# The order of three product groups in the keys behind the burst of a fused attention kernel

**Profile.** One profiled execution on the slowest core, in us unless ns is written; L12 is line 12 of the kernel. 1 busy time (PEld: TensorE's weight loads), 2 busy tenths in 40 slices (PEclk: granted clock), 3 DMA queues, 4 the chain that ended last, 5 costly groups with the idle time before them and its releaser, 6 DMA issues.

```text
span 1619.9 us, 59515 instructions
## 1 busy us (share of the span) xinstructions
PE 1578.2 (97%) x22566; PEld 918.3 (57%) x22566; DVE 1356.4 (84%) x2476; ACT 962.2 (59%) x2009; POOL 1387.8 (86%) x1429
## 2 busy tenths in 40 slices
PE   8899999999999999999999999999999999999993
PEld 3555555555555555555555555555555555555551
DVE  7678888888888888888888888888888888888887
ACT  5455665665665665665665665665665665665654
POOL 4668988988988988988988988988988988888867
PEclk9999999999999999999999999999999999999996
DMA  6756766766766767766767766766767767667652
GB/s 227 187 136 183 203 161 194 200 161 197 200 161 197 200 158 200 199 159 200 199 158 201 197 160 201 198 159 202 195 159 204 193 162 204 193 160 205 160 146 77
DMA packets 388653, 293.72 MB, mean 181 GB/s; under 512 B 296854, under 2 KB 296854, under 8 KB 388380
## 3 DMA queue, kind: packets, MB, share of 16 engines
q1 hardware_dynamic: 345936, 223.54, 51.8%
q10 hardware_dynamic: 42444, 66.37, 13.1%
HBM read 155.46 MB, written 67.24 MB: 137 GB/s over the span
## 4 chain that ended last, share of the span: by engine, by line
PE 93%; POOL 3%; DVE 2%; ACT 1%; issue 1%; DMA 0%; ACTq 0%; POOLq 0%; SPq 0%; DVEq 0%
PE ps_k L1321 8%; PE ps_q L1321 7%; PE ps_v L1321 7%; PE ps_y L1420 7%; PE ps_q L1327 7%; PE ps_k L1327 7%; PE ps_v L1327 7%; PE ps_y L1422 7%; PE ps_q L1336 7%; PE ps_k L1336 7%; PE ps_v L1336 7%; PE ps_y L1425 6%; PE ps_s L1375 6%; PE ps_o L1397 5%; DMA x_t<-in_xt 0%
## 5 line engine op out<-in xcount | busy, mean ns | idle before, releaser
L1115 ACT ACTIVATE q_sb<-ps_q,qk_back 128x512 f32<-128x512 f32 x127 | 87.6, 690 | 360.4 <-PE ps_q L1336 358.4
L486 POOL TENSOR_TENSOR o_sb<-o_sb,x 128x512 f32<-128x512 f32 x122 | 153.6, 1278 | 95.8 <-ACT o_sb L1066 95.6
L451 POOL TENSOR_TENSOR x_t<-x_t,mr_row 128x512 f32<-128x512 f32 x126 | 195.9, 1555 | 7.4 <-DMA mr_row<-x_d 5.2
L458 POOL TENSOR_TENSOR x_t<-x_t,mr_row 128x512 f32<-128x512 f32 x126 | 195.5, 1552 | 0.5
L739 DVE SCALAR_TENSOR_TENSOR x<-ps_y,y_back,bo_row 128x512 f32<-128x512 f32 x125 | 93.8, 750 | 99.4 <-PE ps_y L1425 99.3
L464 POOL TENSOR_TENSOR xT_lo<-x_t,xT_hi 128x512 f16<-128x512 f32 x127 | 163.2, 1285 | 6.3 <-ACT xT L1083 6.2
L1321 PE MATMUL ps_v<-wv_hi,xT_hi 128*128 128x512 f32 x508 | 162.5, 441 | 1.4 <-ACT v_tok L1122 1.4
L728 DVE STREAM_TRANSPOSE qT<-q_sb 128x512 f32<-128x512 f32 x128 | 134.5, 1051 | 34.0 <-ACT q_sb L1115 34.0
L474 POOL TENSOR_TENSOR x<-x,res 128x512 f32<-128x512 f32 x124 | 159.2, 1284 | 3.5 <-ACT x L1066 3.5
L1321 PE MATMUL ps_q<-wq_hi,xT_hi 128*128 128x512 f32 x508 | 161.9, 440 | 0.0
L1321 PE MATMUL ps_k<-wk_hi,xT_hi 128*128 128x512 f32 x508 | 158.1, 433 | 3.4 <-POOL xT_lo L464 1.7
(11 more groups left out here) (215 smaller groups left out, 3593.2 us busy)
## 6 DMA issues: line engine op xcount, KB each, us to landing
x_in<-in_xa SPq DMA_DIRECT2D x64, 512.0 KB, 6.4
x_t<-in_xt SPq DMA_DIRECT2D x64, 512.0 KB, 8.5
k_bd<-kT SPq DMA_DIRECT2D x512, 64.0 KB, 2.9
v_d<-v_tok ACTq DMA_DIRECT2D x128, 256.0 KB, 2.4
v_key<-v_d SPq DMA_DIRECT2D x128, 256.0 KB, 4.4
res<-in_xr SPq DMA_DIRECT2D x64, 512.0 KB, 5.5
p_bd<-pT ACTq DMA_DIRECT2D x500, 64.0 KB, 2.6
out<-o_sb SPq DMA_DIRECT2D x62, 512.0 KB, 7.3
```

The source lines that it names most:

```text
L451: nc.gpsimd.tensor_tensor(x_t[v % 2][:, j, :, :], x_t[v % 2][:, j, :, :], mr_row[v % 2][:, :, 0, j].unsqueeze(1).to_broadcast([P, EC, P]), ...
L458: nc.gpsimd.tensor_tensor(x_t[v % 2][:, j, :, :], x_t[v % 2][:, j, :, :], mr_row[v % 2][:, :, 1, j].unsqueeze(1).to_broadcast([P, EC, P]), ...
L486: nc.gpsimd.tensor_tensor(o_sb[:, v % 2, j, :], o_sb[:, v % 2, j, :], x1[:, v % 3, j, :], ALU.add).then_inc(out_done, 1)
```

**Starting point.**

| what | value |
|---|---|
| median of 3 runs | 1621.95 us (1621.78 to 1622.27) |
| the profiled execution's own time | 1621.66 us |
| its span | 1619.9 us |
| mean granted TensorE clock | 0.992 |
| TensorE products busy (PE) | 1578.2 us, 97% of the span, 22566 instructions |
| TensorE weight loads busy (PEld) | 918.3 us, 57% |
| VectorE (DVE) | 1356.4 us, 84% |
| ScalarE (ACT) | 962.2 us, 59% |
| GpSimd (POOL) | 1387.8 us, 86% |
| TensorE's share of the chain that ended last | 93% |

**Task.**

```python
x = layernorm(x0)                    # 8 x 2048 tokens of 512
q, k, v = x @ Wq.T + bq, x @ Wk.T + bk, x @ Wv.T + bv
q, k, v = split into 16 heads of 32
attn = softmax(einsum('nqhd,nkhd->nhqk', q, k) / sqrt(32))
out = einsum('nhql,nlhd->nqhd', attn, v)
x = x0 + layernorm(out @ Wo.T + bo)
# a second block, whose contribution is layer-normalized again, follows
```

**Change tried.** In `project`, for the keys of an even tile from t = 4 on, the four products of x's 16-bit copy are issued first, those of the high parts second, and those of x's low part last, as before. The first product that starts the sum in the bank is now one of the 16-bit copy. All other projections keep their order.

```diff
             def project(t, k, ps, w_hi, w_lo, w_16, ready):
                 x_hi, x_lo, x_16 = xT_hi[t % 2], xT_lo[t % 2], xT_16[t % 2]
                 n = order.index(k)
+                if t >= 4 and t % 2 == 0 and k == "k":
+                    for e in range(EC):
+                        nc.tensor.matmul(ps, x_16[:, e, :], w_lo[:, e, :], start=e == 0, stop=False)
+                    for e in range(EC):
+                        nc.tensor.matmul(ps, x_hi[:, e, :], w_hi[:, e, :], start=False, stop=False)
+                    for e in range(EC):
+                        mm = nc.tensor.matmul(ps, x_lo[:, e, :], w_16[:, e, :], start=False, stop=e == EC - 1)
+                    mm.then_inc(ready, 1)
+                    return
                 for e in range(EC):
```

**Estimate beforehand.** TensorE was taken to bound the kernel. Keys 0.09 us shorter per pair, 62 times, gave 5.6 us, lowered to 5.2 for a type change: 1616.8 us predicted, range 1614.5 to 1621.8 us.

**Effect.** Run time stayed within half a per cent, down by 0.3%.

The kernel after takes 1617.31 us in the median of 9 runs (1615.63 to 1617.87), the kernel before 1621.95 us in 9 runs on the same chips (1621.17 to 1623.36): a ratio of 0.997 with a 95% interval of 0.996 to 0.9979, or 4.64 us less. It lies in the forecast range of 1614.5 to 1621.8 us. The profiled execution has a span of 1615.6 us after 1619.9 us, at the same granted clock of 0.992.

The account below looks back on a forecast made before the run.

Parts of the forecast that it names:

- TensorE is busy throughout the pairs of tiles: Ten pairs of tiles: TensorE busy for all of 243.20 us, so time after the burst is paid in full per pair.
- One load, and no more, is exposed: High parts right behind the burst: one unhidden weight load makes four products cost 1.12 us, not 0.93, 0.19 us more.
- fixed drain of the burst: Behind the burst: 0.19 us is drain, not load; nothing won, 4.3 us lost, 1626.3 us; slower by over 0.2%: chance 0.07.
- The forecast for the keys of a pair: Even tiles' keys, t from 4 to 126: 2.77 us instead of 2.86, 0.09 us less, 62 times, 5.6 us.
- one more change between number types: New keys: a newly made type change may cost a few ns, so 5.6 us was lowered to 5.2 us.

**Why the prediction was right, and what it missed.**

The main cause of the 4.64 us (1621.95 to 1617.31 us) is that one weight load per pair is exposed on TensorE, the one right behind the burst of 256 small products, and the change puts the load of a 16-bit product there, 98 ns long, in place of the load of a high part, 188 ns long. (Each projection sums four products of the high parts, fp32r, four of x's 16-bit copy and four of x's low part, both fp16.)

**What bounds the kernel.** The forecast said that TensorE is busy throughout the pairs of tiles, so that its time is paid in full. It held: the usual distance from one burst to the next fell from 24.32 to 24.23 us, by the 0.09 us that the loads differ.

**One load, and no more, is exposed.** This was an inference from two numbers that agreed: a group of four high-part products costs 1.12 us behind the burst and 0.93 us elsewhere, and a load lasts 188 ns. The runs bear it out. With just one of the four products of the 16-bit copy moved to the front, the kernel took 1618.1 us against 1622.13 us, close to the whole gain, and the high parts behind that one product cost 0.93 us. With the burst split so that small products stand before the even queries as well, those queries' high parts went from 0.93 to 1.13 us. With the 16-bit copy first at both places, the split kernel got 9.7 us faster (1647.35 to 1637.63 us), twice what the change won at one. The reading that the 0.19 us was a fixed drain of the burst, the forecast's strongest way to a slower kernel, would have left the first group, four products of the 16-bit copy that cost 0.86 us elsewhere, at 0.86 + 0.19 = 1.05 us; it costs 0.97. Nor is it the semaphore waits ahead of the keys: the odd tile's keys have the same kinds of waits in the program and no burst before them, and in the kernel before their high parts (L1321) cost 0.93 us:

```profile
830.21 0.93 PE ps_k L1321 x4
```

Only two lengths of load were tried, though, and each comes with its own number type, so that length and type were not separated at this place.

The high part's load takes 188 ns and the 16-bit copy's 98 ns for the same 128x128 weights. The Trainium skill, "TensorE: Matmul & The Clock Gate", section "Weight-path perf modes — Fast Weight Load (FWL) and DoubleRow", says that the fast load is on for 128 weights of a type that is not FP32 and measures about twice as fast; by that rule the ratio of 188 to 98, 1.9, agrees, if the high parts count as FP32.

That the load is hidden elsewhere is seen in the groups of high parts at 0.93 us for four products, which leaves no room for a load of 188 ns ahead of each. The Trainium skill, "TensorE: Matmul & The Clock Gate", section "Step-by-step: what each phase is for", has TensorE pull a weight load ahead of the products in flight when their row groups don't conflict or when the load goes to the background weight buffer; the trace agrees in that loads start before the products of the group before have ended (a load of the queries started at 800.16 us and the last products of the keys began at 799.51 us and lasted 1.03 us, in the kernel before).

**The sum.** The forecast for the keys of a pair was 0.96 + 0.93 + 0.88 = 2.77 us in place of 2.86, 0.09 us less; times 62 that is 5.6 us, of which it took 5.2. Measured were 0.97 + 0.93 + 0.88 = 2.78 us. By these rounded rows that is 0.08 us less, or 5.0 us in 62 pairs; the distance between bursts is the finer measure and fell by 0.093 us (24.320 to 24.227), or 5.8 us in 62.

**What it missed.** It took 0.4 us off for one more change between number types. That cost does not show in the new keys: 0.93 and 0.88 us are what such groups cost elsewhere. The shortfall came from another place, so that the 5.2 us came nearer to the measured 4.64 than the 5.6 by luck. In a few pairs of the kernel after, the queries behind the new keys start late and pay for their own load. The chain of waits of such a pair in the kernel after (L1320, L1322 and L1324 are the keys' 16-bit copy, high parts and low part, L1330 the queries' high parts):

```profile
1207.66 0.97 PE ps_k L1320 x4
1208.63 0.93 PE ps_k L1322 x4
1209.56 0.88 PE ps_k L1324 x4
1210.44 1.13 PE ps_q L1330 x4
```

and its timeline at the queries' first loads, with the idle time of the load path before them:

```profile
1210.38 0.76 PEld L1330 LDWEIGHTS ps_q<-wq_hi,xT_hi 128*128 128x128 f32 x4 [0.43 <-issue]
```

The load began at 1210.38 us, when it was already needed, and the profile names no wait for it. The products ahead of it are long ones here, and still the group costs 1.13 us in place of 0.93, as much as behind the burst. That speaks for the unhidden load as what costs, and against something peculiar to small products. After the first pair the kernel before has 5 such pairs, in which the queries' high parts take 1.02 to 1.06 us; the kernel after has 6 at 1.12 to 1.15 us. By the distances between bursts, 6 pairs are long in either kernel, by 0.11 to 0.13 us each before and by 0.19 to 0.22 after, 0.5 us more in all. Another 0.6 us is lost in the first pair. In the kernel before, where L1336 is the keys' low part and L1321 the queries' high parts, it reads:

```profile
69.62 0.86 PE ps_k L1336 x4
70.48 1.06 PE ps_q L1321 x4
```

and in the kernel after:

```profile
69.61 0.88 PE ps_k L1324 x4
70.49 0.60 issue
71.09 1.09 PE ps_q L1330 x4
```

The keys started there at 67.71 us against 67.62, ended at the same time for all that, and then the queries came 0.6 us later; the next pair's scores start at 89.89 us against 89.25. Together, 60 x 0.093 = 5.6 us less by the usual distance of the pairs behind it, minus 0.5 and 0.6, is 4.5 us; the spans differ by 4.3. Why the queries' first load is late in those pairs was not tested.

**What to carry to other kernels.**

Where the product engine is the bound, look for the places at which a group costs more than the same group elsewhere, and compare the surplus with the length of one weight load: behind very short products one load is exposed, and it is worth putting the shortest one there. A single product with the short load is enough (1618.1 us with one, 1617.31 us with four), and the same order anywhere else gives nothing (with the queries, the values and the odd tiles' keys reordered in its place the kernel took 1626.06 us against 1622.13 us, 3.9 us more). Keep a burst of small products whole: split into two halves in 61 pairs it made the kernel 25.2 us slower, and still 15.5 us slower with the short load behind both halves.

**What the runs showed of the hardware that was not expected.**

- Entering small products from long 16-bit ones costs as well, 0.14 us, which had been put as the most that it could be: `mixed` took 1.44 us in the chain behind the keys and 1.30 us behind the scores.
- Behind the burst and the keys, the next projection's first load is late in some pairs (6 of the 61 behind the first in the kernel after, 10 of 61 with one product moved), at a cost of up to 0.22 us, with no wait that the profile shows.
- With the order changed only in projections that are not behind the burst, each of those kept its 2.67 us, but the burst got longer, 2.81 us in place of 2.74 in one pair and 0.05 us in the mean, which is 3 us of the 3.9 by which the kernel was slower. The cause is open.
